# Attention B: every second row tile of probabilities turned in 32x32 blocks by the vector engine and placed through DRAM

### What is the reference?

```python
q = (x @ Wq + bq).reshape(B, T, H, HD).transpose(0, 2, 1, 3)
k = (x @ Wk + bk).reshape(B, T, H, HD).transpose(0, 2, 1, 3)
v = (x @ Wv + bv).reshape(B, T, H, HD).transpose(0, 2, 1, 3)
...
score = jnp.einsum('bhqd,bhkd->bhqk', q, k) / jnp.sqrt(jnp.float32(HD))
attn = jax.nn.softmax(score, axis=-1)
out = jnp.einsum('bhqk,bhkd->bhqd', attn, v)
out = out.transpose(0, 2, 1, 3).reshape(B, T, E)
return out @ Wo + bo
```

### What was edited?

Tiles of odd g are turned by TensorE as before. A tile of even g is turned by DVE in 32x32 blocks into one buffer of 128x1024, which the sync queue stores to DRAM (512 KB) and, once that has landed, loads again with four transfers of 128 KB, each to 32 partitions. The turned tiles are laid out anew so that both ways write what the value product reads. The sync queue's order for a batch is written out, with the moves of the tiles between the copies of q, the stores of x and xn and the load of the next x. The sums are no longer turned back and forth: the reciprocals of a unit are spread over 128 columns by ACT, turned by TensorE, and multiplied onto the sums by DVE. The side work between steps gets other places. The rest of the diff passes semaphores in from outside, to stay within their number.

```diff
+            def move_blocks(i, g):
+
+                u, _, _, hh, t = step_of(g)
+                sp.wait_ge(blocks_turned, G // 2 * i + g // 2 + 1)
+                sp.sem_inc(f.passed, 1)
+                if not (isinstance(i, int) and UNITS * i + u < 2):
+                    sp.wait_ge(y_full, UNITS * i + u - 1)
+                    sp.sem_inc(f.passed, 1)
+                n = g // 2
+                sp.dma_start(blocks_out[n, :, :], blocks_t[:, :]).then_inc(blocks_stored, 16)
+                sp.wait_ge(blocks_stored, 16 * (G // 2 * i + n + 1))
+                sp.sem_inc(f.passed, 1)
+                to = prob_t[u % 2][hh][:, :, :].rearrange("p j q -> p (j q)")
+                for b in range(NB):
+                    rows, w = slice(b * SQ, (b + 1) * SQ), T * SQ
+                    sp.dma_start(to[rows, NB * t * w:NB * (t + 1) * w].rearrange("k (s c) -> k s c", c=w),
+                                 blocks_out[n, :, :].rearrange("(s k) (b c) -> b k s c", k=SQ, c=w)[b])\
+                        .then_inc(blocks_moved, 16)
+
+            def batch(i, ahead, before=True):
+                if before:
+                    f.sp_store_x1(sp, i - 1)
+                copy_part(i, 0, 0)
+                move_blocks(i, 0)
+                move_blocks(i, 2)
+                copy_part(i, 1, 0)
+                move_blocks(i, 4)
+                if before:
+                    sp.wait_ge(f.x1_stored, 16 * i)
+                    sp.sem_inc(f.passed, 1)
+                    sp.wait_ge(f.stats2_done, T * i)
+                    sp.wait_ge(f.xn2_ready, T * i)
+                    if ahead:
+                        sp.wait_ge(f.x_loaded, 16 * (i + 1))
+                        sp.sem_inc(f.passed, 1)
+                        f.sp_load(sp, i + 1)
+                    f.sp_store_xn(sp, i - 1)
+                copy_part(i, 0, 1)
+                move_blocks(i, 6)
+                copy_part(i, 1, 1)
+                move_blocks(i, 8)
+                if before:
+                    sp.wait_ge(f.xn_stored, 16 * i)
+                    sp.sem_inc(f.xn2_free, 1)
+                for g in range(10, G, 2):
+                    move_blocks(i, g)
...
             def exps(i, g):
                 key = ("s", g)
                 act.wait_ge(shift_done, G * i + g + 1)
-                if g >= 2:
+                if g >= 2 and by_pe(g):
                     last = ("p", g - 2, 1)
                     act.wait_ge(ring_t.full(last), ring_t.uses(last, i) + 1)
+                elif g >= 2:
+                    act.wait_ge(blocks_turned, G // 2 * i + g // 2)
...
             def turn_prob(i, g):
+                if not by_pe(g):
+                    return
...
                 if j == 0:
-                    pe.wait_ge(y_emptied, UNITS * i + u)
+                    if not (isinstance(i, int) and UNITS * i + u == 0):
+                        pe.wait_ge(y_emptied, UNITS * i + u)
+                    pe.wait_ge(blocks_moved, 16 * NB * (G // 2 * i + STEPS_U // 2 * (u + 1)))
...
                     ins = pe.matmul(y_bank[hh * HD:(hh + 1) * HD, :], v[:, j, h * HD:(h + 1) * HD],
-                                    prob_t[u % 2][hh][:, j, :], start=(j == 0), stop=(j == T - 1))
+                                    keys_first(u, hh)[:, :, j, :], start=(j == 0), stop=(j == T - 1))
...
+            def turn_share(i, u):
+
+                key = ("share", u)
+                pe.wait_ge(share_spread, UNITS * i + u + 1)
+                pe.wait_ge(ring_b.emptied(key), ring_b.uses(key, i))
                 for t in range(TH):
-                    ins = pe.transpose(ring.view(key)[:, t * P:(t + 1) * P], y_sum[:, t * P:(t + 1) * P], ident[:, :])
...
+                    ins = pe.transpose(ring_b.view(key)[:, t * P:(t + 1) * P], share_wide[:, t, :], ident[:, :])
+                ins.then_inc(ring_b.full(key), 1)
...
             def prob_turned(i, g):
                 u, _, _, hh, t = step_of(g)
...
+                key = ("s", g)
+                dve.wait_ge(ring_s.emptied(key), ring_s.uses(key, i) + 1)
+                if not (isinstance(i, int) and G * i + g == 0):
+                    dve.wait_ge(blocks_stored, 16 * (G // 2 * i + g // 2))
+                dve.transpose(blocks_t[:, :].rearrange("p (b j q) -> p j b q", b=NB, q=SQ),
+                              prob[:, g % 2, :].rearrange("p (j b q) -> p j b q", b=NB, q=SQ))\
+                    .then_inc(blocks_turned, 1)
...
+            def share_out(i, u):
+                key = ("share", u)
+                dve.wait_ge(y_full, UNITS * i + u + 1)
+                dve.wait_ge(ring_b.emptied(key), ring_b.uses(key, i) + 1)
+                dve.tensor_tensor(yt[:, u % 2, :], y_bank[:, :], share_t[:, :], ALU.mult).then_inc(y_emptied, 1)
```

More of the change, by code:

```diff
@@ L156, in __init__ @@
         self.xn2_ready = sem("xn2_ready")
-        self.centred2 = sem("centred2")
+        if one_norm:
+            self.centred2 = sem("centred2")
         self.peak_done = sem("peak_done")
@@ L882, with experts @@
 ROUNDS = CAP // 8
-def experts(nc, tag, sem, x_in, xn_in, wg_t, wu_t, wd_t, sg_t, su_t, sd_t, acc, ident, scores, batch_start):
+def experts(nc, tag, sem, x_in, xn_in, wg_t, wu_t, wd_t, sg_t, su_t, sd_t, acc, ident, scores, batch_start,
+            from_pool):
     with ExitStack() as ctx:
@@ L929, in experts @@
         tok_loaded = [sem(f"tok_loaded{n}") for n in range(2)]
-        tok_gathered = [ctx.enter_context(nc.semaphore(f"{tag}_tok_gathered{n}")) for n in range(2)]
+        tok_gathered, scattered = from_pool
         res_loaded = [sem(f"res_loaded{n}") for n in range(2)]
         stored = [sem(f"stored{n}") for n in range(2)]
-        scattered = [ctx.enter_context(nc.semaphore(f"{tag}_scattered{n}")) for n in range(2)]
         take_set = [sem(f"take_set{n}") for n in range(2)]
@@ L1370 @@
 H, HD = 4, 64
+SQ = 32
 HALF = HD // 2
@@ L1377, in attention_b @@
 def attention_b(nc, x_in, w_q, w_k, w_v, b_q, b_k, b_v, w_o, b_o, freq, position, exponent,
-                x_out, xn_out, ident, gate, scores):
+                blocks_out, x_out, xn_out, ident, gate, scores):
     with ExitStack() as ctx:
@@ L1411, in attention_b @@
         prob_t = [[sb("prob_t00", [P, T, BANK]), sb("prob_t01", [P, T, BANK])], [sb("prob_t10", [P, T, BANK]), qk]]
-        y_sum = sb("y_sum", [P, BANK])
-        y_rows = sb("y_rows", [P, TH, P])
         yt = sb("yt", [P, 2, BANK])
+        share_wide = sb("share_wide", [P, TH, P])
+        share_t = sb("share_t", [P, BANK])
+        blocks_t = sb("blocks_t", [P, S])
         def bank(name, n=1):
@@ L1424, in attention_b, with by_pe, keys_first @@
                      [sem(f"last_{name}") for name in ("turn_full", "turned", "logits_full", "logits_taken")])
+        NB = P // SQ
+        def by_pe(g):
+            return g % 2 == 1
+        def keys_first(u, hh):
+            rows = prob_t[u % 2][hh][:, :, :].rearrange("p j q -> p (j q)")
+            return rows.rearrange("p (s b q) -> p s b q", b=T, q=SQ)
         def step_of(g):
@@ L1458, in attention_b, with divides, shares_out @@
         beside = {2 * n: ("parts", *parts_order[3 + n]) for n in range(5)}
[L1459 to L1465, removed]
+        beside.update({g: ("route turn", t) for t, g in enumerate((9, 11, 13, 16, 18, 20, 22, 25))})
+        beside.update({g: ("logits", t) for t, g in enumerate((10, 12, 15, 17, 19, 21, 24, 26))})
+        beside.update({g: ("share", u) for u, g in enumerate((14, 23, 32, 40))})
+        beside.update({28 + t: ("out", t) for t in range(TH)})
+        assert len(beside) == 5 + 2 * T + UNITS + TH
+        def divides(g):
+            return (g - STEPS_U - 1) // STEPS_U if g % STEPS_U == 1 and STEPS_U < g <= G + 1 else None
+        def shares_out(g):
+            return sums_values(g) // STEPS_U if sums_values(g) is not None and sums_values(g) % STEPS_U == 7 else None
         t_keys = [("parts", *part) for part in parts_first[:2]]
         for g in range(LAST):
-            if turns_prob(g) is not None:
+            if turns_prob(g) is not None and by_pe(turns_prob(g)):
                 t_keys += [("p", turns_prob(g), n) for n in range(2)]
-        t_keys += [("back", UNITS - 1), ("forth", UNITS - 1)]
         ring_t = Ring(sem, "t", [b[:, :] for b in t_banks], t_keys)
@@ L1484, in attention_b @@
         y_full, y_emptied = sem("y_full"), sem("y_emptied")
+        blocks_turned, blocks_stored, blocks_moved = sem("blocks_turned"), sem("blocks_stored"), sem("blocks_moved")
         w_loaded, w_high_ready, w_ready = sem("w_loaded"), sem("w_high_ready"), sem("w_ready")
@@ L1491, in attention_b @@
         shift_done, share_done = sem("row_shift_done"), sem("row_share_done")
+        share_spread = sem("row_share_spread")
         raw = qk[:, :, :].rearrange("p t c -> p (t c)")[:, 0:KD * (QK + D)].rearrange("p (k c) -> p k c", k=KD)
@@ L1541, in _ @@
             sp.dma_start(exponent_b, exponent).then_inc(w_loaded, 16)
[L1543 to L1554, removed]
@@ L1556, in _, with copy_part @@
```

(114 more changed lines are left out.)

10 lines of the change are left out of this document (1 added, 9 removed).

### Where does the old version spend its time?

How to read it: one execution, slowest core, us unless ns; L and a number is a source line. 1 busy time by engine, 2 the same in 40 slices (tenths; PEclk the granted TensorE clock), 3 DMA queues, 4 the chain that set the end, 5 groups by cost and what they waited for, 6 DMA issues and landing times. The chain is left out here.

```text
span 3431.0 us, 53957 instructions
## 1 busy us (share of the span) xinstructions
PE 3207.3 (93%) x18644; PEld 2583.3 (75%) x18644; DVE 2101.1 (61%) x3748; ACT 1406.2 (41%) x2589; POOL 1133.4 (33%) x1049
## 2 busy tenths in 40 slices
PE   6999989999999996799999999999979999999997
PEld 6777768888888886566666666666658888888886
DVE  5666647745455553767777677776747755555453
ACT  2333333333344442446454464544633334443442
POOL 2111110015777774211302113021100005777775
PEclk9999989999999998899999999999989999999999
DMA  2111132233454453102012020120122233545453
GB/s 74 61 49 49 37 105 92 92 106 86 97 114 96 96 114 67 40 1 62 25 37 61 0 61 24 37 61 0 50 83 84 92 117 79 105 95 115 96 116 44
DMA packets 200857, 241.91 MB, mean 71 GB/s; under 512 B 15936, under 2 KB 166976, under 8 KB 200768
## 3 DMA queue, kind: packets, MB, share of 16 engines
q1 hardware_dynamic: 151616, 173.59, 16.1%
q0 software_dynamic: 49152, 67.14, 11.8%
HBM read 140.02 MB, written 83.89 MB: 65 GB/s over the span
## 5 line engine op out<-in xcount | busy, mean ns | idle before, releaser
L1103 ACT ACTIVATE f_act_out<-f_bank_g 128x512 f32<-128x512 f32 x384 | 229.5, 598 | 908.2 <-PE f_bank_g L93 908.1
L1251 DVE TENSOR_TENSOR f_h<-f_bank_u,f_act_out 128x512 f32<-128x512 f32 x384 | 265.3, 691 | 383.3 <-ACT f_act_out L1103 175.8
L93 PE MATMUL f_bank_o<-f_w_high,f_h_high 128*128 128x256 f32 x1536 | 430.3, 280 | 5.9 <-DVE f_h_low L1256 5.9
L93 PE MATMUL f_bank_o<-f_w_high,f_h_low 128*128 128x256 f32 x1536 | 430.5, 280 | 0.0
L93 PE MATMUL f_bank_o<-f_w_low,f_h_high 128*128 128x256 f32 x1536 | 429.7, 280 | 0.0
L1925 DVE TENSOR_REDUCE b_row_shift<-b_bank_s 128x1 f32<-128x1024 f32 x256 | 312.0, 1219 | 30.3 <-PE b_bank_s L1728 29.1
L93 PE MATMUL f_bank_g<-f_xt_high,f_w_high 128*128 128x512 f32 x768 | 312.4, 407 | 14.3 <-DVE f_w_low L965 10.2
L1738 PE MATMUL b_bank_t<-ident,b_prob 128*128 128x128 f32 x2048 | 275.7, 278 | 44.5 <-ACT b_prob L1621 44.5
L1738 PEld LDWEIGHTS b_bank_t<-ident,b_prob 128*128 128x128 f32 x2048 | 232.2, 145 | 92.5 <-ACT b_prob L1621 47.3
L93 PE MATMUL f_bank_g<-f_xt_low,f_w_high 128*128 128x512 f32 x768 | 301.1, 392 | 0.0
L93 PE MATMUL f_bank_g<-f_xt_high,f_w_low 128*128 128x512 f32 x768 | 300.5, 391 | 0.0
(11 more groups left out here) (233 smaller groups left out, 6912.1 us busy)
## 6 DMA issues: line engine op xcount, KB each, us to landing
f_tok<-xn SPq DMA_DIRECT2D x32, 512.0 KB, 4.3
f_res<-x SPq DMA_DIRECT2D x32, 512.0 KB, 3.9
f_raw<-in_L_ffn_Wg SPq DMA_DIRECT2D x32, 512.0 KB, 4.2
f_raw<-in_L_ffn_Wu SPq DMA_DIRECT2D x32, 512.0 KB, 5.6
f_raw<-in_L_ffn_Wd SPq DMA_DIRECT2D x32, 512.0 KB, 7.4
a_x<-in_x SPq DMA_DIRECT2D x8, 1024.0 KB, 5.4
x<-a_x SPq DMA_DIRECT2D x8, 1024.0 KB, 4.3
xn<-a_xn SPq DMA_DIRECT2D x8, 1024.0 KB, 4.5
```

Source lines behind the costliest of these rows:

```text
L93: ins = pe.matmul(out, a(k), b(k), start=(first and n == 0), stop=(last and n == total - 1))
L1103: act.activation(act_out[:, f % 2, :], g_bank[f % 2][:, :], ACT.Gelu).then_inc(gelu_done[f % 2], 1)
L1251: dve.tensor_tensor(h[:, f % 2, :], u_bank[f % 2][:, :], act_out[:, f % 2, :], ALU.mult)\
```

### How fast was the old version?

| | us |
|---|---|
| median of 3 runs (range) | 3435.83 (3433.69 to 3436.97) |
| the profiled execution, its own time | 3432.85 |
| its span in the trace | 3431.0 |
| PE busy in the span | 3207.3 (93%) |
| DVE busy | 2101.1 (61%) |
| ACT busy | 1406.2 (41%) |
| probabilities turned by TensorE, 2,048 pieces (L1738), busy | 275.7 |
| row maximum on DVE (L1925), 256 times, mean of one | 1.219 |
| copy of half a turned tile on DVE (L1932), mean of one | 0.689 |

### Faster or slower?

Change in run time: +5.0%.

The changed kernel takes 3606.57 us (median of 4 runs, 3594.63 to 3607.89) against 3434.76 us for the kernel before in the same rounds: a ratio of 1.0499, 95% interval 1.0480 to 1.0518. It is 172 us slower. Its profiled execution took 3605.72 us, with a span of 3603.7 us.

What follows compares the result with a forecast made beforehand. It took the vector engine and waits to pace a batch's first ten row steps and TensorE to bound the next stretch. 3,436 - 88 (turns saved) + 48 (queue waits) = 3,396 us, range 3,335 to 3,460.

Steps and rivals of the forecast that it cites:

- The queue needs some 5.5 us for two steps, which take 5.7 to 6.6: it fits, barely.: Sync queue, each moved tile: 3.2 us for the 512 KB store plus 2 us for four load issues, within two steps.
- It doesn't in the first ten steps ... I put 6 us a batch on it: First ten steps: q copies and 1 MB transfers precede tiles 6 and 8; vector engine and TensorE wait, 48 us in all.
- 11 x 0.85 = 9.4 us. One of the two turns of each unit's sums goes too ... 88 us in all.: TensorE's stretch loses 11 turns, plus about 0.4 us x 4 for sums: about 11 us saved a batch.
- The block turn of the vector engine: Replaces a 689 ns copy every second step; estimated at 1,219 ns, its 1,024-column reduce: +0.5 us each time.
- The 2.5 us a batch: Extra vector-engine time for block turns in a batch's first ten steps, where it was said to have no slack.
- The rival named: Sync queue at 7 us per step pair cancels the gain; 10 us a batch lost early: about 3,470 us; slower 0.27.

### Why was the prediction wrong?

It forecast 3,396 us, in a range of 3,335 to 3,460; the kernel took 3606.57 us against 3434.76, 172 us slower.

The main cause: the way of a tile through DRAM is too long for the last moved tile of each unit of eight steps. From the end of the vector engine's turn it takes 7.7 us (a 512 KB store, the wait for it, four issues, the loads), and 9.0 with the turn. The value product (the matmuls that sum the values from the turned tiles) wanted that tile 5.4 and 5.8 us after it was turned at the second and third unit of a batch, and 1.7 us at the last. TensorE, which bounded the kernel, waits there at every unit: 14.7, 2.2, 2.1 and 6.1 us in one batch, 193.6 us in all eight. After most of these waits it also runs at half clock for some us: four matmuls that take 1.08 us took 1.97.

With the placement left out (the vector engine's blocks written straight into the buffer) the kernel took 3363.5 us, so the way through DRAM costs 243 us and turned a gain of 70 into a loss of 172. TensorE is idle 173 us less in that kernel, and does the same 17,492 matmuls in 70 us less. With only the last moved tile of each unit turned by TensorE again, three quarters of the transfers still in place, it took 3429.3 us: 177 us come back, and TensorE waits for no tile.

Point by point:

- "The queue needs some 5.5 us for two steps, which take 5.7 to 6.6: it fits, barely." This is the step that failed: the fit was judged by the queue's pace, and TensorE's waits for the last tiles outside the first ten steps stood in the sum at nothing. As a pace it held: where nothing else stood in the queue, the store landed in 2.7 us (3.2 were reckoned) and the four issues took 1.7 (2 were), 4.5 us for two steps. But the pace says whether the queue keeps up, not when the last tile arrives. The 3 us in which the loads land are in no term, and the deadline was never set against the whole way of 9.0 us. The Trainium skill ("DMA: Bandwidth & Descriptors", "Anatomy of one DMA — SWDGE (gpsimd) path") gives, for transfers issued by GpSimd, a fixed part of about 2.0 us, mostly completion, and a part by size; an estimate by its figures for 512 KB is 3.2 us. The store measured here, on the sync queue, took 2.7. A 128 KB load took 3.0 us to land, no less than the store of four times its size, so a store and a load one behind the other cost two full landings.
- "It doesn't in the first ten steps ... I put 6 us a batch on it". The mechanism was right (the last moved tile of the first unit stands behind a 1 MB load, a 1 MB store and copies of q; the vector engine was held for 9.2 us at its only block buffer), the size was not: that stretch took 43.0 us, 14.3 more than in the kernel before. And it is not the main term: with the two 1 MB transfers moved behind the tiles of steps 8 and 12 the first wait fell from 14.7 to 7.3 us and the kernel only to 3595.3 us, in a single run, which is no clear difference; with the copies moved as well it took 3593.8 us, with a first wait of 5.0 us and one of 8.5 at the second unit.
- The slow clock was in no term. In the stretch from the first value product to the last score, with equal work on TensorE, 73.3 us against 62.65 without placement is 4.3 us of waits and 6 us that come with the lower clock. Over the whole kernel it is about 70 us.
- "11 x 0.85 = 9.4 us. One of the two turns of each unit's sums goes too ... 88 us in all." Roughly right, a little high: without the placement the kernel is 70 us faster. One part of it did not come: the turned reciprocals with the new layout and order alone, all tiles turned by TensorE, gave 3432.8 against 3433.5 us, nothing, where 13 us (8 batches of 4 x 0.4) were reckoned: TensorE saved 2 us a batch and waited 2.3 us more for the vector engine to empty the bank of sums.
- The block turn of the vector engine, estimated at 1.22 us, took 1.235. The 2.5 us a batch that it was to cost in the first ten steps, which the sum did not list by themselves, did not show: without the placement that stretch took 27.8 us against 28.7 before.
- The rival named, that the sync queue paces every pair of steps at 7 us (3,470 us), had the side right but the wrong mechanism and too small a size. From the tile of step 10 to that of step 30 of the batch read here, a tile did come every 7.1 us, but the queue was busy with it for only 4.5 us and idle for the rest.

What stays open: how much a shorter way (fewer issues, a second queue, two block buffers) would give back with all four tiles moved was not tried. The split of the 243 us into waits and lower clock compares one profiled execution of each kernel. The kernel with three of four tiles moved was expected at 3,390 us and took 39 more: the holds at the block buffer that TensorE feels are 23.2 us of them, the rest is not traced.

### What carries over to other kernels?

When work is moved from the engine that bounds a kernel to a path of chained transfers, set the length of the whole chain against the time between production and first use of the *last* item of a group; that the path keeps up on average says nothing about it. Give the items nearest to the deadline the short way and the early ones the long way: here one tile in four was worth 177 us. A wait on TensorE can cost more than its length, since what follows it can run at half clock: here 173 us of waits brought 70 us of longer matmuls with them.

### What did the runs show of the hardware that was not expected?

Short idle gaps of TensorE were followed by half clock in some places and not in others, and their length did not decide it. In the trace of the change a gap of 2.22 us (ended at 1979.71 us) had matmuls at half speed behind it: 1.08 us for value products that take 0.64, and 0.78 for scores that take 0.48. So had gaps of 2.15 us (2310.82) and 2.09 us (1838.78). Gaps of 2.27 us (2475.31), 2.21 us (2144.36) and 2.10 us (2007.73) had the same matmuls at full speed behind them.

Four issues of a 128 KB load took the sync queue 1.73 us. Two copies of 128 KB took it 2.72 us right behind two 1 MB transfers (1934.31 us), and 1.13 us elsewhere (1903.06).
